# Second product of the half tile with the weight matrix kept as the stationary operand

### What does this kernel compute?

```python
comb = jnp.zeros((n, E), x.dtype).at[jnp.arange(n)[:, None], selected].set(weights)
h = jax.nn.gelu(jnp.einsum('nd,edf->enf', x, w1) + b1[:, None, :])
expert_out = jnp.einsum('enf,efd->end', h, w2) + b2[:, None, :]
out = jnp.einsum('ne,end->nd', comb, expert_out)
```

### What does the change do?

The third tile's second product now loads 128x128 blocks of the weight matrix as the stationary operand, and the 64 rows' activations stream past them. That gives the result transposed, in two blocks of 64 columns (48 matmuls in place of 24). ScalarE copies it to SBUF, TensorE transposes it back in two transposes, and ScalarE scales it out as before. The product stands behind six of the eight chunks of the second full tile; the last two chunks come after it, and the transposes after those. Its output is in bank 6 and no longer in bank 4. GpSimd's wait for the last scatters now stands in front of the final branch, and so holds whether or not the branch is taken; before, it was reached only inside the branch.

```diff
+        y3T = negbeta[:, 0:DC * T3].rearrange("p (c t) -> p c t", c=DC)
...
+            def third_columns(e):
+                act.wait_ge(y3T_mm, e + 1)
+                nc.scalar.copy(y3T[:, :, :].rearrange("p c t -> p (c t)"), bank[6][:, 0:DC * T3]).then_inc(y3T_ok, 1)
...
-                nc.scalar.activation(ysb3[0:T3, :], bank[4][0:T3, 0:D], ACT.Copy,
+                nc.scalar.activation(ysb3[0:T3, :], bank[6][0:T3, D:2 * D], ACT.Copy,
...
                     third_gelus(e)
-                    rows_back(e)
+                    rows_back(e, 0)
+                    third_columns(e)
+                    rows_back(e, 1)
                     third_rows_back(e)
...
+            pool.wait_ge(added, 32 * E)
             tile = pool.alloc_register("pool_tile")
             pool.reg_mov(tile, 0)
             with pool.If(more_tiles(pool, counts) > 0):
-                pool.wait_ge(added, 32 * E)
...
+                if e >= 3:
+                    pe.wait_ge(y3_ok, e - 2)
...
             def third_second_products(e):
-                pe.wait_ge(y_ok, 2 * e + 1)
-                for f in range(FC):
-                    if f % 4 == 0:
-                        pe.wait_ge(hsplit3_ok, 2 * e + f // 4 + 1)
-                    m = second_product(e, f, 4, h3hi, h3lo, 0, T3)
-                m.then_inc(y3_mm, 1)
+                pe.wait_ge(xlo_ok, min(e + 3, E))
+                for c in range(DC):
+                    for f in range(FC):
+                        if c == 0 and f % 4 == 0:
+                            pe.wait_ge(hsplit3_ok, 2 * e + f // 4 + 1)
+                        at = slice(f * D + c * P, f * D + c * P + P)
+                        for k, (ht, wt) in enumerate(((h3hi, whi), (h3lo, whi), (h3hi, wlo))):
+                            m = pe.matmul(bank[6][:, c * T3:c * T3 + T3], wt[:, e, 1, at], ht[:, f, 0:T3],
+                                          start=(f == 0 and k == 0), stop=(f == FC - 1 and k == 2))
+                m.then_inc(y3T_mm, 1)
+
+            def third_transposed_back(e):
+                pe.wait_ge(y3T_ok, e + 1)
+                for c in range(DC):
+                    m = pe.transpose(bank[6][0:T3, D + c * P:D + c * P + P], y3T[:, c, :], ident[:, :])
+                m.then_inc(y3_mm, 1)
...
                     third_first_products(e)
-                    second_products(e)
+                    second_weights(e)
+                    second_products(e, 0, range(FC))
+                    second_products(e, 1, range(FC - 2))
                     third_second_products(e)
+                    second_products(e, 1, range(FC - 2, FC))
+                    third_transposed_back(e)
```

More of the change, by code:

```diff
@@ L282, in gated_block @@
         hsplit3_ok = sem("hsplit3_ok")
+        y3T_mm = sem("y3T_mm")
+        y3T_ok = sem("y3T_ok")
         y3_mm = sem("y3_mm")
@@ L593, in gelus, with rows_back @@
                         gelu(e, 2 * q + r, hact[:, q % 2, r, :], bank[q][:, r * 2 * P:(r + 1) * 2 * P]).then_inc(act_ok, 1)
[L595 to L602, removed]
+            def rows_back(e, t):
+                act.wait_ge(y_mm, 2 * e + t + 1)
+                if e >= 1:
+                    act.wait_ge(added, 32 * e)
+                nc.scalar.activation(ysb[:, t, :], bank[4 + t][:, 0:D], ACT.Copy,
+                                     scale=wcol[:, e % 3, t:t + 1]).then_inc(y_ok, 1)
+            def third_columns(e):
+                act.wait_ge(y3T_mm, e + 1)
+                nc.scalar.copy(y3T[:, :, :].rearrange("p c t -> p (c t)"), bank[6][:, 0:DC * T3]).then_inc(y3T_ok, 1)
             def third_gelus(e):
@@ L629, in second_half @@
                     act.sem_inc(act3_ok, FC)
-                    rows_back(e)
+                    act.sem_inc(y3T_ok, 1)
+                    rows_back(e, 0)
+                    rows_back(e, 1)
                     act.sem_inc(y3_ok, 1)
@@ L1453, in third_first_products, with second_weights @@
                     first_product(e, q, T3, x3h, x3l).then_inc(h3_mm, 1)
-            def second_products(e):
+            def second_weights(e):
                 pe.wait_ge(hi_ok, split_of(2 * e + 1))
@@ L1461, in second_products @@
                     pe.wait_ge(y3_ok, e)
-                for t in range(2):
-                    for f in range(FC):
-                        if t == 0 and f % 2 == 0:
-                            pe.wait_ge(hsplit_ok, 4 * e + f // 2 + 1)
-                        m = second_product(e, f, 4 + t, hhi[e % 2], hlo[e % 2], t)
+            def second_products(e, t, chunks):
+                for f in chunks:
+                    if t == 0 and f % 2 == 0:
+                        pe.wait_ge(hsplit_ok, 4 * e + f // 2 + 1)
+                    m = second_product(e, f, 4 + t, hhi[e % 2], hlo[e % 2], t)
+                if f == FC - 1:
                     m.then_inc(y_mm, 1)
             def third_second_products(e):
-                pe.wait_ge(y_ok, 2 * e + 1)
-                for f in range(FC):
-                    if f % 4 == 0:
-                        pe.wait_ge(hsplit3_ok, 2 * e + f // 4 + 1)
-                    m = second_product(e, f, 4, h3hi, h3lo, 0, T3)
+                pe.wait_ge(xlo_ok, min(e + 3, E))
[12 more added lines that the diff above has]
+                    m = pe.transpose(bank[6][0:T3, D + c * P:D + c * P + P], y3T[:, c, :], ident[:, :])
                 m.then_inc(y3_mm, 1)
@@ L1481, in second_half @@
                     third_first_products(e)
-                    second_products(e)
+                    second_weights(e)
+                    second_products(e, 0, range(FC))
+                    second_products(e, 1, range(FC - 2))
                     third_second_products(e)
+                    second_products(e, 1, range(FC - 2, FC))
+                    third_transposed_back(e)
                 with pe.Else():
                     pe.sem_inc(h3_mm, 4)
-                    second_products(e)
+                    pe.sem_inc(y3T_mm, 1)
+                    second_weights(e)
+                    second_products(e, 0, range(FC))
+                    second_products(e, 1, range(FC))
                     pe.sem_inc(y3_mm, 1)
```

### What does the profiler show before the change?

How to read it: one execution, slowest core, us unless ns; L and a number is a source line. 1 busy time by engine, 2 the same in 40 slices (tenths; PEclk the granted TensorE clock), 3 DMA queues, 4 the chain that set the end, 5 groups by cost and what they waited for, 6 DMA issues and landing times.

```text
span 177.5 us, 4517 instructions
## 1 busy us (share of the span) xinstructions
PE 161.9 (91%) x1617; PEld 140.2 (79%) x1617; DVE 119.3 (67%) x308; ACT 108.6 (61%) x263; POOL 85.1 (48%) x95
## 2 busy tenths in 40 slices
PE   6899998989999896999999999999999999998910
PEld 6766667889989785889888888988888988887810
DVE  1367498784739899991997991897992896393000
ACT  2327687697598277654868763877772894662110
POOL 5002144364076120633846767847876704553660
PEclk9999999965996999999999999999999999999995
DMA  5979920014224997948477989485969110520622
GB/s 143 196 227 309 368 84 4 0 59 139 49 63 124 336 365 234 291 159 195 96 240 209 225 227 245 122 234 178 258 204 269 37 18 0 63 34 8 75 37 33
DMA packets 24819, 27.32 MB, mean 154 GB/s; under 512 B 4938, under 2 KB 20050, under 8 KB 24786
## 3 DMA queue, kind: packets, MB, share of 16 engines
q1 hardware_dynamic: 19490, 21.08, 37.8%
q0 software_dynamic: 3888, 5.26, 17.0%
q10 hardware_dynamic: 1408, 0.54, 2.0%
HBM read 21.12 MB, written 5.75 MB: 151 GB/s over the span
## 4 chain that ended last, share of the span: by engine, by line
PE 63%; DVE 15%; issue 7%; ACT 6%; POOL 3%; DMA 2%; POOLq 2%; ACTq 0%; DVEq 0%
PE bank L1428 27%; PE bank L1420 13%; PE bank L1190 9%; DVE wlo L1017 6%; DVE xs L1099 2%; ACT whi L508 2%; PE bank L1230 2%; PE bank L1242 2%; PE bank L1289 2%; DMA out_rows<-sim,ids 2%; ACT shared L577 1%; PE bank L1219 1%; PE bank L1206 1%; DVE xs L1096 1%; POOLq L58 1%
## 5 line engine op out<-in xcount | busy, mean ns | idle before, releaser
L1017 DVE SCALAR_TENSOR_TENSOR wlo<-stage,whi 128x1024 f16<-128x1024 f32 x32 | 37.7, 1219 | 7.3 <-ACT whi L508 4.5
L577 ACT ACTIVATE shared<-bank,b_sb 128x256 f32<-128x256 f32 (+1 forms) x96 | 32.9, 428 | 12.2 <-DVE xs L1099 5.0
L797 POOL DMA_INDIRECT out_rows<-sim,ids x16 | 28.0, 1749 | 25.5 <-ACT sim L601 14.2
L508 ACT ACTIVATE whi<-stage 128x1024 f16<-128x1024 f32 x32 | 31.9, 1051 | 0.0
L1190 PE MATMUL bank<-ones 128*128 128x128 bf16 x317 | 27.4, 251 | 1.8 <-POOL ident L687 1.7
L1190 PEld LDWEIGHTS bank<-ones 128*128 128x128 bf16 x317 | 24.3, 117 | 5.1 <-issue 2.9
L778 POOL DMA_INDIRECT xg<-xn_rows,ids x16 | 19.0, 1186 | 14.4 <-DVE ids L1067 5.6
L1428 PE MATMUL bank<-whi,xs 128*128 128x256 f16 x128 | 21.6, 272 | 0.5 <-ACT sim L601 0.5
L1428 PE MATMUL bank<-whi,xn 128*128 128x256 f16 x128 | 21.6, 273 | 0.0
L786 POOL DMA_INDIRECT ctx_sb<-xn_rows,ids x8 | 12.4, 1552 | 16.9 <-DVE neggamma L1091 16.0
L601 ACT ACTIVATE sim<-bank,wcol 128x256 f32<-128x256 f32 x16 | 7.8, 489 | 19.9 <-PE bank L1428 16.0
(11 more groups left out here) (174 smaller groups left out, 354.8 us busy)
## 6 DMA issues: line engine op xcount, KB each, us to landing
stage<-in_L_ffn_w SPq DMA_DIRECT2D x64, 256.0 KB, 4.7
xs<-in_x SPq DMA_DIRECT2D x4, 256.0 KB, 6.4
xn_rows<-xn SPq DMA_DIRECT2D x4, 256.0 KB, 2.6
out_rows<-xs SPq DMA_DIRECT2D x4, 256.0 KB, 3.3
xn_rows<-xg SPq DMA_DIRECT2D x1, 528.0 KB, 7.6
out_rows<-xg SPq DMA_DIRECT2D x1, 512.0 KB, 9.0
out_rows<-sim,ids POOLq DMA_INDIRECT x23, 4.6
ctx_sb<-in_ctx ACTq DMA_DIRECT2D x1, 256.0 KB, 4.1
```

The costliest lines, as they stand in the source:

```text
L508: nc.scalar.activation(whi[:, e, which, r], w_stage(i)[:, r], ACT.Copy, scale=W_SCALE).then_inc(hi_ok, 1)
L577: return nc.scalar.activation(dst, src, ACT.Gelu_apprx_tanh, bias=b1_sb[:, e * FC + f:e * FC + f + 1], scale=1.0 / (X_SCALE * W_SCALE))
L797: pool.indirect_dma_start(out=out, out_offset=rows_of(e * JT + t), in_=ysb[:, t, :], in_offset=None, compute_op=ALU.add).then_inc(added, 16)
L1017: v.scalar_tensor_tensor(out=wlo[:, e, which, r], in0=w_stage(i)[:, r], scalar=W_SCALE, in1=whi[:, e, which, r], op0=ALU.mult, op1=ALU.sub ...
```

### How fast was the old version?

| what | value |
|---|---|
| median of 3 runs | 179.56 us (179.47 to 180.91) |
| profiled execution | 179.32 us, its span 177.5 us |
| PE busy | 161.9 us (91%), 1617 matmuls |
| VectorE, ScalarE, GpSimd busy | 119.3, 108.6, 85.1 us |
| mean granted clock of TensorE | 0.959 |
| chain that ended last | PE 63%, DVE 15%, issue 7%, ACT 6% |
| third tile, matmuls of second product | 96 (four experts of eight, 24 each) |

### Did it help?

The edit cost 1.6% of the run time.

The changed kernel took 182.35 us (median of 4 runs, 181.35 the lowest), the kernel before 179.51 us (4 runs). The ratio is 1.0157 with a 95% interval of 1.0095 to 1.0219. Medians are over all executions, while ratios leave out the slow ones, which for these kernels are those more than 1.5% above the fastest of the same kernel. The profiled execution took 182.42 us and has a span of 180.7 us, 3.2 us more than the 177.5 us of before. Where the 3.2 us lie is read by cutting the span at marks that both traces have.

A forecast was written before the change was run, and what follows sets the result against it. TensorE was taken to bound the expert stage. From 179.56 us, 2.6 us gained in four third tiles and 1.0 us lost to GpSimd's wait at the end gave 178.0 us, range 176.5 to 179.7.

The forecast's parts named there:

- the cost lies between 0 and 2.2 us, and I take 1.0: End of span: GpSimd's new wait costs 0 to 2.2 us, unclear whether the end hangs on GpSimd or the transfer.
- The size of the wait itself, 2.2 us: After GpSimd's last scatter issue ends at 173.13, the wait would hold GpSimd to 175.4, 2.2 us longer.
- 0.7 us in each of four: Third tile's second product on TensorE: 1.93 us in place of 2.64, for each of four experts.
- The pace of 0.029 us: New second product's 64-column matmuls start 0.029 us apart, as in the third tile's first product; 48 take 1.40 us.
- the wait for VectorE's split at the twelfth matmul: TensorE starts twelve matmuls early, waits some 0.3 us for VectorE's split, then does the other 36 from about 149.6.
- the hidden copy on ScalarE: ScalarE's copy of the new product, about 0.3 us, hides behind the six matmuls held back (0.66 us).
- ScalarE's crowded end: ScalarE's two evictions now stand back to back, which may take 0.2 us back once.
- The strongest way to a slower kernel: Wait costs full 2.2 us; ScalarE's late copy turns each 0.7 gain into 0.3 loss: 183.0 us; slower by over 1%: 0.03.

### Why the prediction of 178.0 us was wrong

The prediction was 178.0 us with a range of 176.5 to 179.7: 2.6 us gained in four third tiles, 1.0 us lost to GpSimd's wait at the end. It came out at 182.35 us, slower. In the profiled spans the difference of +3.2 us is 2.1 us gained in the expert stage, 0.1 us lost ahead of it, and 2.8 and 2.4 us lost at the end.

**The main cause is GpSimd's wait for the last scatters, now in front of the final branch.** It costs 2.8 us of span: from the end of GpSimd's last scatter issue to the end of the span it is 4.4 us in the kernel before and 7.2 us in the changed one. With only that wait moved in front of the branch, the kernel before took 181.48 us against 179.31 us (ratio 1.0136); with only that wait put back, the changed kernel took 178.17 us (ratio 0.9927). Eight profiles of seven kernels show this distance at two levels and nowhere between: 4.37 to 4.65 us without the wait, 7.17 to 7.25 with it. The parts are in the trace. GpSimd's program ends with a drain instruction, and the span ends about 0.2 us after it. In the changed kernel the wait is over 2.2 us after the end of the last issue (173.53 to 175.75), register steps, the branch and the way to the drain take 0.7 us, and the drain 3.98 us, as in all four profiles with the wait. In the kernel before, the steps and the start of the drain come before or under the last issue, and the drain ends 4.1 us after that issue (173.13 to 177.2); the last transfer lands at 175.3 us, hidden under the drain. So 2.2 + 0.7 + 4.0 us stand for 4.1: 2.8 us more. What the drain does in its 4 us no run shows.

**The step that failed** is the sentence "the cost lies between 0 and 2.2 us, and I take 1.0". The size of the wait itself, 2.2 us, was right: the last scatter released GpSimd 3.8 us after the start of its issue (171.97 to 175.75). Two other things were wrong. The end of the span hangs on GpSimd's drain and not on the transfer, so nothing of the wait is hidden, and 1.0 us was a guess. And 2.2 us was no upper bound: the steps between the wait and the drain, which had run under the last issue, now come behind the wait. The trace of the kernel before had the drain in it, from 171.0 to 177.2 us, and behind it only the last 0.2 us of the span.

**What the prediction left out** is a second cost of 2.4 us in the same end. The last expert has no third tile, so TensorE jumps over a path which the change had lengthened by 26 matmuls, from 120 to 146. It then stood 2.6 us where it had waited 0.45 us. Without that branch the wait was 0.46 us again and the kernel took 180.34 us, 2.0 us less; with 96 unexecuted matmuls written into the old kernel's path it stood 1.82 us, though the time (180.68 us, ratio 1.0025, interval 0.998 to 1.007) did not move clear of the noise. The idle time by itself is nearly free, since the scatters have a chain of their own: with the stall and the clock at full level the last issue moved by 0.4 us (8.67 for 8.27). But in three of the four profiles with the stall TensorE was then granted 1.2 GHz for about 3 us, which in the expert stage of the four profiles without the stall never happened while TensorE worked, and in the changed kernel the last issue moved by 2.4 us. Of the 2.0 us between the two, 0.3 us are a longer stall (TensorE resumes 2.80 us after the eviction's start and not 2.48) and the rest goes with the lower clock. The Trainium skill ("Runtime: NRT & Kernel Launch", "Instruction fetch mechanics") says that a taken branch whose target lies outside the fetched window has to fetch it first. The two experiments fit it. The page of the profile lists 22 transfers of the instruction queue q8 in the changed kernel, 21 without the branch and 20 before; in each of the four profiles with the stall one such transfer lies at the jump and TensorE resumes 1.8 to 2.0 us after its end (in the changed kernel it runs from 161.22 to 162.14 us, and TensorE resumes at 164.12), and without the branch there is none at that place. But the kernel before has one there too (163.03 to 163.91) and no stall, so the fetch as the cause of the stall is likely and not shown; that the jump makes it is shown.

**The gain in the tiles was right in mechanism and near in size.** Predicted were 0.7 us in each of four, less 0.2 us once: 2.6 us. Measured were 2.2 us, tile by tile, and 2.1 us over the whole expert stage. The pace of 0.029 us, the wait for VectorE's split at the twelfth matmul and the hidden copy on ScalarE all came as described. The mis-sized term is 0.7 us for every tile: it was read at expert 5, where the old product started 0.1 us after the split was complete. From the end of the split to the end of the tile's part (the transposes for the next third tile) it took 2.83 us there and 2.09 after the change, a gain of 0.74. In the other three the old product had started before the split's second half was done, and the same distance was 2.38, 2.67 and 2.66 us, against 2.08 to 2.09: gains of 0.30, 0.59 and 0.57. The new form needs the second half after twelve matmuls of 0.029 us, the old one after twelve of 0.11 us, so the old one had hidden part of the wait. The four gains make 2.2 us. No run shows the 0.2 us at ScalarE's crowded end by itself.

**The strongest way to a slower kernel**, as the prediction told it, was half right: a full wait at the end, and ScalarE's copy a microsecond late in each tile, 183.0 us. The first was so, and cost 2.8 us and not 2.2. The second was not, so that 183.0 us lies near the measured 182.35 us is luck: the copy ended at 149.86 us at expert 5, and the next transposes started at 150.05.

What stays open: how often the clock falls behind the stall; whether the length of the path or the place to which the jump leads makes the stall; and why of four jumps over such a path only the last one stalls TensorE for long. The trace offers a reason for the last: the other three stand behind 48 matmuls of the next expert's first product (before expert 6's second product from 150.69 to 156.04 us), under which a stall of the sequencer could hide, and the last one behind two transposes only. No run tests it.

### What carries over to other kernels?

A wait behind the last transfer of a kernel costs the whole time from the end of its issue to its landing when the engine that waits is the last to finish, and what follows the wait on that engine no longer runs under the issue; look in the trace for what the end of the span hangs on, the steps of the sequencer included. When a path under a branch grows, count its cost for the case that it is not taken as well, above all where an engine's short idle time can be followed by a lower clock. A saving per tile should be read at every tile, because waits that are hidden in some are not in others.

### What did the runs show of the hardware?

- 48 fp16 matmuls with 64 columns of moving data, each with a 128x128 load of its own, run 0.029 us apart at the full clock, while the profile gives each load 98 ns: with 256 columns loads of the same shape go at 0.11 us. So the recorded length of a load is not its pace, and the loads do not set the 0.11 us.
- At the last expert TensorE stood 1.8 to 2.6 us behind a jump whose skipped path had 146 or 216 matmuls, and under 0.5 us (an eviction's wait) where the skipped path had 120 or there was no jump. Three earlier jumps over 146 matmuls, each behind 48 matmuls of other work, showed no stall in the changed kernel.
- GpSimd's program ended in every profile with a drain, and the span 0.2 us after it. Where all its scatters had landed before, the drain took 3.98 us in four of four profiles; where the last one had not, it ended 4.1 to 4.4 us after the end of the last issue.
- After such a stall the granted clock fell to 0.50 for about 3 us in three of four profiles, though TensorE had been back at work for 0.5 to 0.8 us when it fell (164.12 to about 164.8 us in the changed kernel).
